# Mixed strips computed in place by half-height products, in an eight-core windowed-attention kernel

**Profile.** One profiled execution on the slowest core, in us unless ns is written; L12 is line 12 of the kernel. 1 busy time (PEld: TensorE's weight loads), 2 busy tenths in 40 slices (PEclk: granted clock), 3 DMA queues, 4 the chain that ended last, 5 costly groups with the idle time before them and its releaser, 6 DMA issues. The chain is left out here.

```text
span 218.2 us, 3408 instructions; the slowest of 8 cores (216.1 to 218.2 us)
## 1 busy us (share of the span) xinstructions
PE 172.8 (79%) x1358; PEld 85.1 (39%) x1358; DVE 149.5 (69%) x223; ACT 87.7 (40%) x168; POOL 88.2 (40%) x57
## 2 busy tenths in 40 slices
PE   2959499873399997998899999957764747989992
PEld 0332285231233432476624444344442423523430
DVE  2854796967078899986662219996999999952501
ACT  2003734055004642334203488775666564801210
POOL 0000594069395922260200450865867576600000
PEclk9976979999599999999999999997999999999999
DMA  7980029995919740000002001310000000000001
GB/s 203 271 243 0 0 47 198 237 201 117 249 38 218 155 96 3 0 3 0 3 2 96 0 0 32 83 35 0 0 0 0 3 0 2 0 0 0 0 3 48
DMA packets 3760, 14.09 MB, mean 65 GB/s; under 512 B 672, under 2 KB 928, under 8 KB 2720
## 3 DMA queue, kind: packets, MB, share of 16 engines
q1 hardware_dynamic: 3664, 13.74, 26.2%
q10 hardware_dynamic: 80, 0.13, 0.2%
HBM read 4.43 MB, written 0.26 MB: 22 GB/s over the span
## 5 line engine op out<-in xcount | busy, mean ns | idle before, releaser
L691 POOL TENSOR_TENSOR uS<-eS,vS 128x1024 f32<-128x1024 f32 x14 | 30.6, 2215 | 39.7 <-ACT vS L731 23.2
L1616 POOL TENSOR_TENSOR hc<-hS,cs 128x1024 f32<-128x1024 f32 x15 | 35.2, 2351 | 15.4 <-PE PS L1433 6.9
L1607 DVE TENSOR_TENSOR_SCAN hS<-da,PS 128x1024 f32<-128x1024 f32 x16 | 36.6, 2286 | 1.8 <-ACT da L1539 0.4
L951 DVE TENSOR_TENSOR on<-PS,rden 128x1024 f32<-128x1024 f32 x16 | 19.5, 1219 | 14.8 <-PE PS L883 14.4
L1433 PE MATMUL PS<-cst,hc 128*128 128x128 f32 x104 | 15.1, 290 | 15.2 <-POOL hc L1616 15.2
L883 PE MATMUL PS<-uM,tapsM 128*32 128x256 f32 x256 | 16.9, 408 | 8.6 <-DMA uM<-uS 8.2
L769 ACT ACTIVATE tmp<-PS,shift 128x128 f32<-128x128 f32 x28 | 8.0, 369 | 38.0 <-PE PS L897 38.0
L1546 ACT ACTIVATE cs<-PS 128x1024 f32<-128x1024 f32 x15 | 15.3, 1023 | 16.9 <-PE PS L1427 16.9
L1599 DVE TENSOR_TENSOR PS<-dtu,PS 128x1024 f32<-128x1024 f32 x16 | 19.4, 1211 | 2.1 <-PE PS L1412 2.1
L1433 PEld LDWEIGHTS PS<-cst,hc 128*128 128x128 f32 x104 | 12.2, 147 | 21.3 <-POOL hc L1616 20.6
L960 DVE STREAM_TRANSPOSE oT<-on 128x1024 f32<-128x1024 f32 x16 | 19.6, 1232 | 0.0
(11 more groups left out here) (305 smaller groups left out, 264.2 us busy)
## 6 DMA issues: line engine op xcount, KB each, us to landing
uM<-uS SPq DMA_DIRECT2D x16, 512.0 KB, 6.7
x<-in_x SPq DMA_DIRECT2D x3, 512.0 KB, 5.5
x<-in_x SPq DMA_DIRECT2D x2, 256.0 KB, 7.2
cst<-in_consts SPq DMA_DIRECT2D x1, 512.0 KB, 10.6
rope<-in_rope SPq DMA_DIRECT2D x1, 512.0 KB, 4.0
pb<-in_pack_b SPq DMA_DIRECT2D x1, 414.0 KB, 9.6
taps<-in_band SPq DMA_DIRECT2D x1, 256.0 KB, 8.7
sel<-in_select SPq DMA_DIRECT2D x1, 256.0 KB, 10.4
```

The source lines that it names most:

```text
L691: G.tensor_tensor(*weighted(k, hh), ALU.mult).then_inc(u_pool, 1)
L951: V.tensor_tensor(on[:, i % 2, :, :], PS[:, bank:bank + 2, :].rearrange("p k n -> p (k n)").rearrange("p (s d) -> p s d", d=DH), rden[:, h ...
L1607: V.tensor_tensor_scan(hS[:, n % RING, :], da[:, n % RING, :], banks(b_bank(n)), 0.0, ALU.mult, ALU.add).then_inc(scan_done, 1)
L1616: G.tensor_tensor(hc[:, n % HC_RING, :], hS[:, n % RING, :], cs[:, n % CS_RING, :], ALU.mult).then_inc(hc_done, 1)
```

**Timings so far.**

| what | value |
|---|---|
| median of 3 runs | 221.89 us (221.18 to 222.09) |
| the profiled execution: its time / span of its slowest core | 219.99 us / 218.2 us |
| TensorE busy | 172.8 us, 79% |
| VectorE busy | 149.5 us, 69% |
| GpSimd busy | 88.2 us, 40% |
| multiplication by the inverse, VectorE, one unit (L951) | 1219 ns |
| transposition, VectorE, one unit (L960) | 1232 ns |
| inverse of one block's denominators (L964) | 0.51 us |
| forming one half slot on GpSimd (L691), 14 of them | 2215 ns in the mean |
| copies `uM<-uS`, 16 DMAs of 512 KB each as the page counts it | 6.7 us from issue to landing |
| GpSimd's products waiting for the copies `uM<-uS` | 16.6 us in 3 waits |
| TensorE's products waiting for the copies `uM<-uS` | 8.2 us in 2 waits |

**Computes.**

```python
kv = einsum('cd,bdxy->bcxy', w_kv, x);  k, v = kv[:, :32], kv[:, 32:]
sim = einsum('hld,bdxy->bhlxy', queries * scale, k)
attn = softmax(unfold(sim) + rel_pos_bias, axis=3)     # over the 9 neighbours
out = einsum('bhljxy,bdjxy->blhdxy', attn, unfold(v))  # weighted sum of v
out = einsum('oc,blcxy->bloxy', w_out, out)
```

**Patch.** The tiles `uM`, the 16 copies and both rings are gone: `uS` keeps all 9 slots. An M unit takes its two halves from two neighbouring slots, by products over 64 partitions each, accumulated in PSUM in two turns; in a turn the two halves write different banks. An A unit's two strips go through one product of 512 columns instead of two of 256. GpSimd forms the half slots in a list's order, after VectorE's four; the sums of blocks 0 and 1 are added after the tenth, the others after the last. The denominators come in two parts, in banks of their own. At the beginning, ScalarE takes the exponential of sim first, VectorE prepares the taps after the maximum rather than before, and evicts all of the turned exponentials; `values(0)` goes ahead of the bias products, and four warming products become six, with one more before sim. The last block's shift is added by GpSimd ahead of time.

```diff
-        uS = sb0("uS", [P, S_RING, HEADS, BD])
-        uM = sb0("uM", [P, M_RING, HEADS, BD])
+        uS = sb0("uS", [P, SLOTS, HEADS, BD])
...
-        WARM = (1, 1, 1, 1)
+        WARM = (2, 2, 1, 1)
+        POOL_HALVES = ((2, 0), (3, 0), (2, 1), (3, 1), (4, 0), (4, 1), (5, 0), (6, 0), (5, 1), (6, 1),
+                       (7, 0), (8, 0), (7, 1), (8, 1))
...
-            for k in range(DVE_SLOTS, SLOTS):
-                weight(k)
-                if k >= 5:
-                    added(k - 5)
-            for blk in range(4, LAST):
-                added(blk)
+            eng.wait_ge(u_dve, 2 * DVE_SLOTS)
+            for n, (k, hh) in enumerate(POOL_HALVES):
+                weight(k, hh)
+                if n == 9:
+                    added(0)
+                    added(1)
+            xb = xblock(x, slice(0, PAIRS), LAST)
+            for blk in range(2, LAST):
                 added(blk)
+                if blk == 2:
+                    eng.wait_ge(shift_ready, 1)
+                    ins = G.tensor_tensor(xb, xb, shift[:, :].unsqueeze(2).unsqueeze(3).broadcast_to([P, PAIRS, 2, 2 * W]), ALU.add)
+                    ins.then_inc(x1_pool, 1)
-        def mixed_sync(eng):
-            for k in range(SLOTS):
-                slot_ready(eng, k, 1)
-                for m, part in ((k, slice(64, P)), (k - 1, slice(0, 64))):
-                    if 0 <= m < MIXED:
-                        mixed_free(eng, m)
-                        eng.dma_start(uM[part, m % M_RING, :, :].rearrange("p h n -> p (h n)"),
-                                      uS[part, k % S_RING, :, :].rearrange("p h n -> p (h n)")).then_inc(m_full[m // 2], 16)
...
+                bank = 2 * (i % CONV_RING)
+                if mixed:
+                    for turn in range(2):
+                        if turn:
+                            eng.wait_ge(upper_done, 2 * (2 * ORDER[blk][1] + hh + 1))
+                        for h in range(HH):
+                            for part in range(2):
+                                rows, r = slice(64 * part, 64 * part + 64), part ^ turn
+                                ins = E.matmul(PS[32 * h:32 * h + 32, bank + r, :], tapsM[rows, hh * HH + h, r, :],
+                                               uS[rows, first + 1 - part:first + 3 - part, hh * HH + h, :],
+                                               start=(turn == 0), stop=(turn == 1), tile_position=(64 * part, 32 * h))
+                                if turn == 0 and h == HH - 1:
+                                    ins.then_inc(upper_done, 1)
+                else:
+                    u_in = uS[:, first:first + 2, :, :]
                     for r in range(2):
                         for h in range(HH):
-                            w = (tapsM if mixed else taps)[:, hh * HH + h, r, :]
-                            u_in = (uM[:, k % M_RING, hh * HH + h, :] if mixed else uS[:, k % S_RING, hh * HH + h, :])
-                            ins = E.matmul(PS[32 * h:32 * h + 32, 2 * (i % CONV_RING) + s, r * BD:(r + 1) * BD], w, u_in,
-                                           start=True, stop=True, tile_position=(0, 32 * h))
+                            ins = E.matmul(PS[32 * h:32 * h + 32, bank + r, :], taps[:, hh * HH + h, r, :],
+                                           u_in[:, :, hh * HH + h, :], start=True, stop=True, tile_position=(0, 32 * h))
```

More of the change, by code:

```diff
@@ L405, in gn0_pe @@
             E.matmul(PS[:, 6, 0:HEADS], A["wk"][0:DH, :], qs[:, :], start=True, stop=True).then_inc(simw_ps, 1)
+            E.matmul(PS[:, 5, :], x[:, 0, 0:P], x[:, 0, 0:HALF], start=True, stop=True)
         def gn0_dve(eng):
@@ L412, in gn0_dve, with aggregated, squared @@
             V.memset(w1[:, :, :], 0.0).then_inc(wb_zero, 1)
+            def aggregated(g):
+                return V.bn_aggr(mv[:, g, :], st[:, g, 0:2, :])
+            def squared(g):
+                return V.scalar_tensor_tensor(mv[:, g, 1:2], mv[:, g, 0:1], mv[:, g, 0:1], mv[:, g, 1:2], ALU.mult, ALU.add)
             for g in range(PAIRS):
@@ L417, in gn0_dve @@
                     eng.wait_ge(load_x3, 16)
[L418 to L421, removed]
+                ins = V.bn_stats(st[:, g, 1, :], x[:, g, HALF:T])
+                if g < PAIRS - 2:
+                    dve_link(eng, ins)
+                    dve_link(eng, aggregated(g))
+                    squared(g)
+            dve_link(eng, ins)
+            aggregated(PAIRS - 2)
+            dve_link(eng, aggregated(PAIRS - 1))
+            squared(PAIRS - 2)
+            squared(PAIRS - 1).then_inc(gn_sums, 1)
             V.tensor_copy(m0[:, :], mv[:, :, 0])
@@ L537, in turned @@
         def turned(eng, k):
-            eng.wait_ge(x1_pool, (3, 4, 6, 7)[k // 2])
+            eng.wait_ge(x1_pool, (3, 5, 7, 8)[k // 2])
             if k // 2 == 3:
@@ L575, in program @@
         UNITS = 2 * len(ORDER)
-        S_RING, M_RING, CONV_RING, TMP_RING = 4, 4, 3, 4
+        CONV_RING, TMP_RING = 3, 4
         DVE_SLOTS = 2
+        POOL_HALVES = ((2, 0), (3, 0), (2, 1), (3, 1), (4, 0), (4, 1), (5, 0), (6, 0), (5, 1), (6, 1),
+                       (7, 0), (8, 0), (7, 1), (8, 1))
         LAST = len(ORDER) - 1
@@ L581, in program @@
         BK_O = 6
-        WARM = (1, 1, 1, 1)
+        BK_V = (0, 1, 6, 7, 4)
+        BK_D = (3, 5)
+        WARM = (2, 2, 1, 1)
         qs = sb0("qs", [DH, HEADS])
@@ L627, in program @@
         u_pool = sem("u_pool")
-        m_full = [sem(f"m_full{p}") for p in range(MIXED // 2)]
+        upper_done = sem("upper_done")
         cv_full = sem("cv_full")
@@ L649, in slot_ready, with summed, group_of, sums_of @@
             else:
[L650 to L670, removed]
+                eng.wait_ge(u_pool, POOL_HALVES.index((k, hh)) + 1)
+        def summed(blk, g):
+            return PS[:, BK_O + blk % 2, g * P:(g + 1) * P].rearrange("p (r s n) -> p s r n", r=2, s=2)
+        def group_of(blk):
+            kind, p = ORDER[blk]
+            return p + (4 if kind == "M" else 0)
+        def sums_of(blk):
+            return blk + 1 + (blk >= 3)
         def weighted(k, hh):
@@ L676, in weighted @@
             v = vS[:, k, :, :].rearrange("p q c -> p (q c)").rearrange("p (b d) -> p b d", d=DH)
-            return (uS[:, k % S_RING, heads, :].rearrange("p h (b d) -> p h b d", d=DH), e,
+            return (uS[:, k, heads, :].rearrange("p h (b d) -> p h b d", d=DH), e,
                     v.unsqueeze(1).broadcast_to([P, HH, B, DH]))
@@ L684, in l0_pool, with weight @@
             G.memset(vcm[:, :, HP - 1:HP, :], 0.0).then_inc(pads, 1)
-            def weight(k):
+            def weight(k, hh):
                 eng.wait_ge(eS_first if k < 4 else eS_ready, 1)
                 eng.wait_ge(vS_ready, k // 2 + 1)
-                slot_free(eng, k)
-                for hh in range(2):
-                    G.tensor_tensor(*weighted(k, hh), ALU.mult).then_inc(u_pool, 1)
+                G.tensor_tensor(*weighted(k, hh), ALU.mult).then_inc(u_pool, 1)
             def added(blk):
@@ L697, in added @@
                                 ALU.add).then_inc(x1_pool, 1)
-            for k in range(DVE_SLOTS, SLOTS):
-                weight(k)
-                if k >= 5:
-                    added(k - 5)
-            for blk in range(4, LAST):
-                added(blk)
-        def mixed_sync(eng):
-            for k in range(SLOTS):
-                slot_ready(eng, k, 1)
-                for m, part in ((k, slice(64, P)), (k - 1, slice(0, 64))):
-                    if 0 <= m < MIXED:
-                        mixed_free(eng, m)
-                        eng.dma_start(uM[part, m % M_RING, :, :].rearrange("p h n -> p (h n)"),
-                                      uS[part, k % S_RING, :, :].rearrange("p h n -> p (h n)")).then_inc(m_full[m // 2], 16)
-        def l0_act(eng):
-            taps_act(eng)
+            eng.wait_ge(u_dve, 2 * DVE_SLOTS)
[6 more added lines that the diff above has]
+            for blk in range(2, LAST):
+                added(blk)
+                if blk == 2:
+                    eng.wait_ge(shift_ready, 1)
+                    ins = G.tensor_tensor(xb, xb, shift[:, :].unsqueeze(2).unsqueeze(3).broadcast_to([P, PAIRS, 2, 2 * W]), ALU.add)
+                    ins.then_inc(x1_pool, 1)
+        def l0_act(eng):
+            eng.wait_ge(nmax_ready, 1)
+            eng.wait_ge(pads, 1)
+            S.activation(es[:, 1:E_ROWS - 1, :].rearrange("p r w -> p (r w)"),
+                         PS[:, 0:2, :].rearrange("p k n -> p (k n)")[:, W:W * (E_ROWS - 1)], ACT.Exp,
+                         bias=nmax[:, 0:1]).then_inc(es_ready, 1)
             eng.wait_ge(bias0_ready, 1)
-            eng.wait_ge(pads, 1)
             def evac_values(n):
@@ L731, in evac_turned, with evac_den @@
                 S.activation(vS[:, 2 * k:2 * k + n, :, :].rearrange("p s q c -> p (s q c)"),
-                             PS[:, k, 0:n * BD], ACT.Copy).then_inc(vS_ready, 1)
```

(104 more changed lines are left out.)

2 lines of the change are left out of this document (removed).

**Predicted.** TensorE was taken to bound the attention units: third unit near 34 us, thirteen 2.87 us periods to 71.3, plus 3.2 for stops and 1.5 for statistics, 76.0 against 87.22. That 11.2 us gain gave 210.7 us, range 205 to 218.

**Effect.** New time over old: 0.940, so faster.

The changed kernel takes 208.22 us (207.44 to 208.71) where the kernel before, timed beside it, takes 221.53 us: a ratio of 0.940, 95% interval 0.936 to 0.944, or 13.3 us less. The profiled spans of the eight cores lie between 202.7 and 206.5 us (before: 216.1 to 218.2).

A forecast was written before the change was run, and what follows sets the result against it.

The forecast's parts named there:

- The units are bound by TensorE at 2.87 us when it isn't starved: Attention stage: an unstarved unit takes TensorE 2.87 us, 1.93 of banded products and 1.08 of projection; VectorE needs 2.7.
- A mixed unit's stop between its turns costs 0.4 us: Attention stage, mixed units: the stop between their two turns adds about 0.4 us eight times, 3.2 us.
- The rival: Mixed units' partition halves take turns: products 3.9 us instead of 1.93, kernel near 224 us; slower was given 0.08.
- VectorE first, then GpSimd, costs little: Forming slots: VectorE about 1.2 us each, done near 28 us; GpSimd 27 us plus two sums, to about 58, not limiting.
- The 2.49 us of the prediction: Forming slots before the change: VectorE's cost of a half slot while GpSimd forms slots too; GpSimd's was 2.80 us.
- The third unit starts near 34 us, so the last one's products at 76.0 against 87.22: 11.2 us: Attention stage: estimated third start, thirteen periods to 71.3 us, then 3.2 for stops and 1.5 for statistics; 11.2 us gained.
- The stage stands still for the copies because GpSimd waited for ring slots that copies still read: Attention stage before: TensorE idles 6.74 us before products at 57.95, GpSimd waits 10.01 before 45.42; the change removes slot waits.
- The layers behind start earlier by as much: Layers after the attention stage: a chain that starts earlier by the stage's whole gain, 11.2 us.

**Why the prediction was right, and where it was off.**

The forecast was 210.7 us, with a range of 205 to 218 and faster as the likely side; the kernel takes 208.22. The main cause of the 13.3 us is this: the copies that assembled the mixed strips kept TensorE waiting, through their volume on full DMA engines, their in-order queue and the ring of four slots, and the change takes all three away at once. It is shown by the kernel before with these three relieved and nothing else changed (each copy moves four of the eight heads, leaving out the others; the copy of the lower partitions first in the queue; a ring of eight slots): 210.54 us, 11.1 us less than the kernel before beside it, with every copy still issued. How much of this the ring has beside the other two is not shown. And the change needs the nine slots: the changed kernel with the waits of a ring of four put back took 221.44 us, as slow as the kernel before. Of what it lost in the attention stage, 6.2 us are the waits themselves and 7.2 us come from block sums that GpSimd's order puts behind the last slot. In the traces the sum is 10.3 us of stalls gone (46.25 us from the fourth unit to the last, where twelve periods and the statistics make 35.9), 2.9 us lost to the stops inside seven mixed units, and 5.7 us from the beginning (the fourth unit at 35.26 instead of 40.97 us): 13.1 us.

Step by step, each step of the prediction in a few words:

- "The units are bound by TensorE at 2.87 us when it isn't starved." Right: A units run 2.86 us apart after the change.
- "A mixed unit's stop between its turns costs 0.4 us." Right: 0.41. The rival, products of the two partition halves taking turns, is refuted: a mixed unit's two turns take 1.09 us each, not 1.93 each.
- "VectorE first, then GpSimd, costs little." Right and better: VectorE's four products took 4.63 us instead of 9.96, and GpSimd was never waited for. Letting GpSimd start at once cost 3.3 us by the medians (211.5 us) and 3.1 us in the trace. The Trainium skill, "SBUF — State Buffer", section Who interferes with whom, says that a VectorE instruction with two SBUF inputs contends with a GpSimd one that reads SBUF; the trace agrees: 2.99 us for each product of VectorE's beside GpSimd, 1.22 without. The 2.49 us of the prediction averages one undisturbed and three disturbed products.
- "The third unit starts near 34 us, so the last one's products at 76.0 against 87.22: 11.2 us." This is the term of the sum that was mis-sized. The third unit's products started at 32.40 us and the last unit's at 74.07: 13.1 us. The beginning gave more than was put down, 5.7 us up to the fourth unit. Taken back one at a time, the split of the denominators is worth 3.4 us (211.66 us with both parts first) and GpSimd's later start 3.3 (211.5 us); the two overlap and can't be added.
- "The stage stands still for the copies because GpSimd waited for ring slots that copies still read." This step named one of three reasons, and failed as the whole of them; its size in the sum was right all the same, as that came from counting undisturbed periods. With a ring of eight slots GpSimd waited for no copy, and the time was 222.03 us, unchanged. The long wait ahead of the second mixed block had two causes that end within 1 us of each other: GpSimd, waiting for a free slot, formed the slot that the block needed only at 49.3 us, and the copy of that slot stood in the queue behind one that waited for the first mixed block's last product, until 50.3. Putting the copy of the lower partitions first gave 4.3 us (217.81); what was left was volume, since adding the ring of eight to it gave nothing (218.09) and halving the bytes as well gave 210.54. The Trainium skill, "SBUF — State Buffer", section Door 1: The DMA port swizzle, gives about 218 GB/s as the asymptote for transfers over partitions 0 to 63; the copies span 64 partitions and the trace is near it, 225 GB/s in the mean while the engines were full (205 to 246 in stretches of 2 us).
- Left out of the sum: the granted clock. After 6.7 us without a product TensorE ran at 0.50 (1.2 GHz) and needed 3.35 us for products that take 1.93 at full clock. It is a part of the 10.3 us of stalls that counting undisturbed periods took away, so the sum held it unnamed. It counts in the beginning too: with both parts of the denominators ahead of the first unit TensorE stood nearly idle from 24 to 28 us, the granted clock was 0.50 from 28 to 32, and the first unit's products took 3.56 us instead of 1.92. In the changed kernel the granted clock was 1.00 there.
- "The layers behind start earlier by as much." Right within the spread of the cores: 13.1 us at the last unit's products, 13.3 in the medians. The slowest cores' spans differ by 11.7 us (218.2 and 206.5), so between these two traces the layers behind took 1.4 us longer; why is open.

**What to carry to other kernels.**

Where several waits feed one another (a ring, an in-order queue, a full transfer path), undoing one may show nothing, as the ring of eight did here (222.03 us against 222.18); count the time by undisturbed periods for the size of a gain, but test all of them together before naming the cause. Taking copies away makes the source live longer: check that there is room for it (nine slots fit because the copies' tile went), or the ring takes the gain back, and see what stands behind the late work in each engine's order. In an in-order queue, put what is needed next ahead of what must wait, whatever the loop's natural order.

**What the runs showed of the hardware.**

- Sixteen SBUF-to-SBUF copies over 64 partitions each filled the DMA engines at about 225 GB/s, 2.3 us for 512 KB. From issue to landing they took 6.7 us in the median; with half the bytes alone, 4.3 us.
- Two elementwise engines that read SBUF side by side won hardly anything: VectorE took 2.99 us instead of 1.22 for a half slot, and GpSimd up to 2.96 instead of 1.98 (durations of single products). Eight half slots were done 11.8 us after VectorE began when side by side, and 12.5 us in turns; but in turns VectorE's four, which the first units need, were done after 4.6 us instead of 10.0.
- Products over 64 partitions in the two halves of the array, writing different banks, ran side by side: 1.09 us for a turn of eight, 512 columns each, where eight over 128 partitions take 1.92.
